# An attention stage on one Trainium2 core: values behind every pair's scores, and exponentials, statistics and factors in other places of the engines' orders

## The chip, the cores and the metric

The kernel runs on one core of a Trainium2 chip. The metric is the device time of one execution in microseconds (us). The kernel before has a median of 752.41 us over three runs (750.1 to 752.62). One more execution was profiled.

## What is computed

Four residual blocks over x of shape (4, 512, 512), each on a layer-normalised x: a routed gated unit with weights from the context (expert by token id), a mixture of eight experts with the two best kept, attention against the context, and a dense layer with eight low-rank experts. The change lies in the attention alone:

```python
def _L1_xattn_ref(q, k, v, gamma):
    B, Dq, Lq = q.shape
    Dv, Lk = (v.shape[-2], v.shape[-1])
    h = N_HEAD
    ...
    qk = jnp.einsum('bhdq,bhdl->bhql', qh, kh) * scale
    sm = jax.nn.softmax(qk, axis=-1)
    ret = jnp.einsum('bhql,bhdl->bhdq', sm, vh)
    return gamma * ret.reshape(B, Dv, Lq)
...
x = x + jnp.tanh(g_ffn[0]) * _L0_ffn_ref(...)
x = x + jnp.tanh(g_xattn[1]) * _L1_xattn_ref(_layernorm(x, axis=-1), ctx_2048, ctx_2048, L1_xattn_gamma)
```

The rows of a batch are the feature axis of the attention here: eight heads of 64 rows each attend over 512 columns.

## The kernel before

The program is written engine by engine: each engine has its own list of instructions, carried out in the order in which the code writes them, with semaphores between the lists. No scheduler changes that order.

The 2048 rows of x are 16 tiles of 128 rows, kept on the chip in `xs`. The attention works on a tile after the other. A tile holds two heads (r = 0 and 1, 64 partitions each), and its 512 query columns are cut into four blocks of 128. A **pair** u is one block of both heads, so a tile has four pairs, and the stage 64. `step4(k, u)` is one step of an engine's list around pair u; two tiles (eight steps) are one turn of a loop, with the first and last two tiles written out.

In the step of pair u PE transposes the probabilities of pair u (`transposed`, L1572, into banks 4 and 5), makes the scores of pair u + 2 (`score`, L1558), and in every even step adds the values of the two pairs before (`values`, L1589). At the first pair of a tile it also spreads the factors of the tile before (one over the sum of the exponentials, times the gate) over 128 columns (`factors`, L1602); they are written to the bank that the values of the next tile use. ACT makes the exponentials of pair u + 1 from the scores and the row maxima, one for each head (`exponent`, L819), copies bank 4 out as transposed probabilities (`probs`, L827), copies the factors out (`factors`, L832), and makes the normalised query of the next tile (`query`, L807). DVE takes the row maxima of pair u + 1 (`score_max`, L1228), copies bank 5 out (`probs`, L1235), inverts the sums (`inverse_sums`, L1241 and L1246), multiplies values and factors (`attention`, L1255), and takes the layer norm's statistics and mean of the tile after next (`query_stats`, L1216, and `query_mean`, L1223).

POOL works beside them, a turn for each tile t: the scale and shift of the query of tile t + 2 (L527, L529, L621), the first gather of tile t + 4 and the second of tile t + 3 (L548, indirect DMAs that add the mixture's rows of the block before into `xs`), and the addition of the attention's result of tile t - 1 into `xs` (L634). SP loads keys (`kraw`) and values (`vraw`) of the tile after next.

Waits that matter here: PE's transposes of pair u wait for both exponentials of pair u and for both copies of pair u - 1 (banks 4 and 5 are free then). The values of a tile's first pair wait for the factors copy of the tile before (`inv_done`). `query_stats` of tile n waits for both gathers of tile n (`comb2`); POOL's scale of tile n waits for `query_mean` of tile n:

```python
def query_scale(t):
    n = NT1 + TT + t + 1
    inverse_deviation(slice(t % 2, t % 2 + 1), stats_ready, rstd_ready, n, DH ** -0.5)
...
for t in range(TT):
    ...
    if t + 2 < TT:
        query_scale(t + 2)
    first(t + 4)
    second(t + 3)
    if 1 <= t < TT - 1:
        add_attention(t - 1)
```

In the last two tiles the first work of the dense layer (`step3`) is mixed into the steps of pairs 61 to 65.

Of the kernel before, what the change touches and what calls it, by code (L numbers as in the profile page):

```python
# [31 lines left out]
KT = D // P  # L32
# [70 lines left out]
def program(nc, x, tok, ctx, ctxT, small, gw, w1T, b1, w2T, wall, bw, out):  # L103
    outer = ExitStack()
    with outer:
# [153 lines left out]
        first_part, attention = ExitStack(), ExitStack()  # L259
# [94 lines left out]
        def there(k, u):  # L354

            return not isinstance(k, int) or 0 <= 8 * k + u < PAIRS

        def later(k, u, n):

            return not isinstance(k, int) or 8 * k + u >= n  # L360
# [4 lines left out]
        def score_bank(u, r):  # L365
            return bank[2 * (u % 2) + r][:, :]
# [297 lines left out]
        def _(sc):  # L664
# [145 lines left out]
            def exponent(k, u, r):  # L810
                n, m = 16 * k + 2 * u + r, 2 * u + r
                j, i = m % RING, m % (4 * KT)
                if m % (2 * KT) == 0 and later(k, u, 2 * KT):
                    sc.wait_ge(s_inv, 2 * k + (m // (2 * KT) - 1))
                sc.wait_ge(s_max, n + 1)
                if later(k, u, 2):
                    for h in range(2):
                        sc.wait_ge(pT_psum[h], 8 * k + (u - 1))
                sc.activation(prob[:, j * S:(j + 1) * S], score_bank(u, r), ACT.Exp, bias=negm[:, j:j + 1],  # L819
                              accum_out=esum[:, i:i + 1]).then_inc(s_exp, 1)  # L820
# [8 lines left out]
            def factors(t):  # L829
                for r in range(2):  # L830
                    sc.wait_ge(inv_psum[r], t.i + 1)
                sc.activation(buf(inv_row, t.b), bank[7 - t.b][:, :], copy).then_inc(inv_done, 1)  # L832

            def step4(k, u):
                if there(k, u + 1):
                    exponent(k, u + 1, 0)
                if u % KT == 1 and there(k, u - 2):
                    factors(tile(k, u // KT - 1))
                if there(k, u):
                    probs(k, u)  # L840
                if there(k, u + 1):
                    exponent(k, u + 1, 1)
                if u % KT == 0 and there(k, u - KT) and there(k, u + KT):
                    query(tile(k, u // KT + 1))

# [75 lines left out]
        def _(v):  # L921
# [285 lines left out]
            def query_stats(t):  # L1207
                if isinstance(t.i, int) and t.i < PLAIN:
                    v.wait_ge(y_here[t.i][0], 16)
                    step(v.tensor_tensor(xtile(t.i), xtile(t.i), buf(yt, 2 * t.i), ALU.add))  # L1210
                    v.wait_ge(y_here[t.i][1], 16)
                    v.tensor_tensor(xtile(t.i), xtile(t.i), buf(yt, 2 * t.i + 1), ALU.add).then_inc(x_sum, 1)
                    v.wait_ge(x_sum, t.i + 1)
                else:
                    v.wait_ge(comb2[t.b], 32 * (t.r + 1 - SKIP[t.b]))
                v.bn_stats(st[:, 6 * t.b:6 * t.b + 6], xtile(t.i)).then_inc(q_stats, 1)  # L1216
# [8 lines left out]
            def score_max(k, u, r):  # L1225
                m = 2 * u + r
                v.wait_ge(s_score[r], 8 * k + (u + 1))
                v.tensor_reduce(negm[:, m % RING:m % RING + 1], score_bank(u, r), X, ALU.max, negate=True).then_inc(s_max, 1)  # L1228
# [19 lines left out]
            def attention(t):  # L1248

                for r in range(2):  # L1250
                    v.wait_ge(av_ready[r], KT * t.i + KT)
                v.wait_ge(inv_done, t.i + 1)
                if not isinstance(t.i, int) or t.i >= 2:
                    v.wait_ge(x_added, t.i - 1)
                v.tensor_tensor(buf(av, t.b), bank[6 + t.b][:, :], buf(inv_row, t.b), ALU.mult).then_inc(av_done, 1)  # L1255

            def step4(k, u):
                for r in range(2):
                    if there(k, u + 1):
                        score_max(k, u + 1, r)  # L1260
                if there(k, u):
                    probs(k, u)
                if u % KT == 1 and there(k, u - 2):
                    attention(tile(k, u // KT - 1))
                if u % KT == 3 and there(k, u):
                    inverse_sums(tile(k, u // KT))
                if u % KT == 1 and there(k, u) and there(k, u + 8):
                    query_stats(tile(k, u // KT + 2))
                if u % KT == 2 and there(k, u) and there(k, u + 8):
                    query_mean(tile(k, u // KT + 2))  # L1270

            v.memset(f32(lowT_hi[LR:P, :]), 1.0).then_inc(low_ones, 1)
# [98 lines left out]
        def _(pe):  # L1371
# [235 lines left out]
            def step4(k, u):  # L1607
                if there(k, u):
                    transposed(k, u)
                if there(k, u + 2):  # L1610
                    score(k, u + 2)
                if u % 2 == 0 and there(k, u - 2):
                    if u % KT == 0:
                        factors(tile(k, u // KT - 1))
                    values(k, u - 2)
                    values(k, u - 1)

            for u in range(-2, 8):
# [126 lines left out]
```

## Time and profile before

| | |
|---|---|
| median of three runs | 752.41 us |
| the profiled execution: its time, its span | 754.94 us, 753.2 us |
| PE busy over the span | 632.8 us (84%) |
| DVE, ACT, POOL busy over the span | 507.5, 421.9, 334.5 us |
| granted TensorE clock, mean over the span | 0.947 |
| 557.80 to 582.50 us (two tiles of attention): PE, DVE, ACT, POOL busy | 22.07, 18.18, 17.94, 11.06 us |
| the same stretch: granted TensorE clock | 1.00 (2.4 GHz) |

The span runs from the first to the last instruction of the profiled execution; its time is some 1.7 us longer. The attention takes the part from about 454 to 660 us. Busy time of PE is that of pipelined matmuls, whose ends are modelled, so two rows of PE can overlap; the distance between two starts is the better measure. A row of the timeline merges instructions that follow one another and gives the idle time ahead of it, with what ended that.

### The profile page before, as it was taken

Reading aid. Unit: us, or ns where it says so; the run is one execution under the profiler, and the core shown is the slowest. Engines: PE = TensorE matmul, PEld = TensorE weight load, DVE = VectorE, ACT = ScalarE, POOL = GpSimd, SP = SyncE. Lnnn points to the kernel's source line nnn. Section 1 sums busy time; section 2 is a strip of 40 time slices with the busy share of each in tenths; the row PEclk is TensorE's granted clock in tenths of the full one; section 3 lists DMA queues with packets and bytes.
Section 4 is the critical chain, followed back from the end, with each engine's and each line's share of the span. In section 5 each row is a group of like instructions: output and inputs, shape, how many; then the busy total and the mean of one; then the engine's idle time right before and its main releaser. Section 6 shows DMA issues by size and latency. Waiting matters only on the chain.

```text
span 753.2 us, 16672 instructions
## 1 busy us (share of the span) xinstructions
PE 632.8 (84%) x4871; PEld 484.9 (64%) x4872; DVE 507.5 (67%) x981; ACT 421.9 (56%) x886; POOL 334.5 (44%) x396
## 2 busy tenths in 40 slices
PE   2499999948537999999999926898889888779997
PEld 2388888835436788777877713656666666556775
DVE  8545555317774888888888857777777777654653
ACT  4133333313655877778777726777767767643320
POOL 4422222048256777777777625453535341232200
PEclk9999999977856999999999978999999999998999
DMA  6156666539583332323223243545344431000112
GB/s 225 56 163 215 221 218 200 170 72 140 143 323 112 112 97 98 111 88 108 96 99 112 70 137 92 100 76 100 72 98 73 94 70 43 2 1 29 56 57 84
DMA packets 34719, 83.44 MB, mean 111 GB/s; under 512 B 4413, under 2 KB 4413, under 8 KB 33918
## 3 DMA queue, kind: packets, MB, share of 16 engines
q1 hardware_dynamic: 23518, 55.24, 21.6%
q0 software_dynamic: 11168, 27.79, 17.4%
q8 instruction: 16, 0.26, 0.1%
q14 instruction: 17, 0.14, 0.1%
HBM read 59.43 MB, written 23.59 MB: 110 GB/s over the span
## 4 chain that ended last, share of the span: by engine, by line
PE 67%; DVE 10%; issue 8%; ACT 6%; POOL 5%; DMA 3%; ACTq 1%; DVEq 0%; SPq 0%; POOLq 0%
PE bank L1383 39%; PE bank L1589 7%; PE bank L1572 5%; PE bank L1535 4%; PE bank L1558 4%; PE bank L1374 4%; POOL xs L548 3%; ACT prob L819 3%; PE bank L1602 2%; PE bank L1509 1%; POOL id L385 1%; DVE hT_lo L1176 1%; DMA xs<-y_dram,row 1%; DVE st L972 1%; DVE from_e L953 1%
## 5 line engine op out<-in xcount | busy, mean ns | idle before, releaser
L588 POOL TENSOR_TENSOR w_lo<-w,w_hi 128x352 fp32r<-128x352 f32 x117 | 107.3, 946 | 51.4 <-ACT w_hi L756 51.4
L819 ACT ACTIVATE prob<-bank,negm 128x512 f32<-128x512 f32 x128 | 87.9, 688 | 34.6 <-DVE negm L1228 29.7
L1228 DVE TENSOR_REDUCE negm<-bank 128x1 f32<-128x512 f32 x128 | 81.5, 678 | 6.0 <-PE bank L1558 4.7
L1558 PE MATMUL bank<-kraw,xq 64*128 64x512 f32 x256 | 71.5, 632 | 14.0 <-ACT xq L807 14.0
L756 ACT ACTIVATE w_hi<-w 128x704 fp32r x78 | 61.8, 793 | 35.9 <-PE bank L1383 29.9
L548 POOL DMA_INDIRECT xs<-y_dram,row x42 | 66.6, 1585 | 33.6 <-DMA y_dram<-ysb 23.1
L527 POOL TENSOR_SCALAR ve<-mv 128x1 f32<-128x1 f32 x51 | 10.0, 196 | 154.7 <-DVE mv L1223 91.5
L1235 DVE COPY pT<-bank 128x512 f32<-128x512 f32 x64 | 43.9, 687 | 45.1 <-PE bank L1572 44.9
L1572 PEld LDWEIGHTS bank<-ident,prob 64*128 64x128 f32 x1024 | 37.7, 138 | 54.8 <-issue 54.8
L1572 PE MATMUL bank<-ident,prob 64*128 64x64 f32 x1024 | 45.5, 228 | 22.3 <-ACT prob L819 22.3
L1589 PEld LDWEIGHTS bank<-pT,vraw 128*64 128x64 f32 x1024 | 56.1, 137 | 11.4 <-issue 11.4
L1589 PE MATMUL bank<-pT,vraw 128*64 128x128 f32 x1024 | 62.1, 274 | 0.0
L1383 PE MATMUL bank<-w_hi,x2T_hi 128*128 128x352 f32 x156 | 55.0, 352 | 1.4 <-DVE x2T_lo L1152 1.4
L532 POOL DMA_INDIRECT xg<-x_in,tab x19 | 21.7, 1144 | 76.1 <-DVE xn L977 72.5
L1383 PE MATMUL bank<-w_lo,x2T_hi 128*128 128x352 f32 x156 | 51.3, 329 | 0.0
L1383 PE MATMUL bank<-w_hi,x2T_lo 128*128 128x352 f32 x156 | 51.2, 328 | 0.0
L1163 DVE TENSOR_TENSOR w_lo<-w,w_hi 128x512 fp32r<-128x512 f32 x78 | 50.0, 678 | 1.4 <-ACT w_hi L762 1.4
L827 ACT ACTIVATE pT<-bank 128x512 f32<-128x512 f32 x64 | 38.0, 593 | 21.2 <-PE bank L1572 21.2
L1158 DVE TENSOR_TENSOR w_lo<-w,w_hi 128x352 fp32r<-128x352 f32 x39 | 46.4, 1189 | 3.1 <-ACT w_hi L756 3.1
L762 ACT ACTIVATE w_hi<-w 128x512 fp32r x78 | 46.7, 624 | 2.1
L532 POOL DMA_INDIRECT xg<-xn_dram,tab x39 | 41.9, 1076 | 10.5 <-DVE grow L1147 4.8
L1029 DVE TENSOR_TENSOR aT_lo<-bank,aT_hi 128x512 fp32r<-128x512 f32 x19 | 13.1, 691 | 46.9 <-ACT aT_hi L688 46.9
(242 smaller groups left out, 1677.9 us busy)
## 6 DMA issues: line engine op xcount, KB each, us to landing
y_dram<-ysb SPq DMA_DIRECT2D x58, 256.0 KB, 2.0
w<-w1T_in SPq DMA_DIRECT2D x8, 704.0 KB, 4.3
craw<-ctxT_in SPq DMA_DIRECT2D x4, 1024.0 KB, 8.2
xs<-x_in SPq DMA_DIRECT2D x8, 512.0 KB, 5.0
xn_dram<-xn SPq DMA_DIRECT2D x4, 1024.0 KB, 5.0
kraw<-ctx_in SPq DMA_DIRECT2D x16, 256.0 KB, 2.5
vraw<-ctxT_in SPq DMA_DIRECT2D x16, 256.0 KB, 2.7
out<-res SPq DMA_DIRECT2D x16, 256.0 KB, 2.0
```

Source lines behind the costliest of these rows:

```text
L532: pool.indirect_dma_start(out=buf(xg, b), out_offset=None, in_=src, in_offset=bass.IndirectOffsetOnAxis(ap=table[:, i:i + 1], axis=0)).the ...
L548: pool.indirect_dma_start(out=xs[:, t * D:(t + 1) * D], out_offset=None, in_=y_dram, in_offset=bass.IndirectOffsetOnAxis(ap=row, axis=0), ...
L588: pool.tensor_tensor(buf(w1_lo, i, H2), first_weights(e, i), f32(buf(w1_hi, i, H2)), ALU.subtract).then_inc(w1_lo_pool, 1)
L756: sc.activation(w1_hi[:, i * H2:(i + 2) * H2], first_weights(e, i, 2), copy).then_inc(w1_hi_done, 1)
L762: sc.activation(buf(w2_hi, i), second_weights(e, i), copy).then_inc(w2_hi_done, 1)
L819: sc.activation(prob[:, j * S:(j + 1) * S], score_bank(u, r), ACT.Exp, bias=negm[:, j:j + 1], accum_out=esum[:, i:i + 1]).then_inc(s_exp, 1)
L1163: v.tensor_tensor(buf(w2_lo, i), second_weights(e, i), f32(buf(w2_hi, i)), ALU.subtract).then_inc(w2_lo_done, 1)
L1228: v.tensor_reduce(negm[:, m % RING:m % RING + 1], score_bank(u, r), X, ALU.max, negate=True).then_inc(s_max, 1)
L1383: ins = pe.matmul(dst, a, b, start=start and n == 1, stop=stop and n == 3 * len(pairs))
L1558: pe.matmul(score_bank(u, r), xq[head(r), t.b * D + i * P:t.b * D + (i + 1) * P], kraw[head(r), t.b * D:(t.b + 1) * D], start=True, stop=T ...
L1572: ins = pe.transpose(bank[4 + h][:, (r * KT + i) * DH:(r * KT + i + 1) * DH], prob[head(h), p:p + P], ident[head(h), head(h)])
L1589: ins = pe.matmul(bank[6 + t.b][head(r), q * P:(q + 1) * P], vraw[:, v:v + DH], pT_of(u, r, i), start=i == 0, stop=i == KT - 1)
```

## The change

On PE, `values` of pair u - 1 follow the scores in every step, where before two pairs' values followed in every even step. On ACT, both exponentials of pair u + 1 stand ahead of the factors copy and of the copy of pair u; before, the second stood behind that copy. On DVE, the statistics of the query move from behind the copy of a tile's pair 1 to ahead of the copy of pair 0, the mean from behind the copy of pair 2 to behind that of pair 1, and the product of values and factors from behind the copy of pair 1 to ahead of that of pair 2. No instruction is added or removed.

```diff
             def step4(k, u):
                 if there(k, u + 1):
                     exponent(k, u + 1, 0)
+                    exponent(k, u + 1, 1)
                 if u % KT == 1 and there(k, u - 2):
                     factors(tile(k, u // KT - 1))
                 if there(k, u):
                     probs(k, u)
-                if there(k, u + 1):
-                    exponent(k, u + 1, 1)
                 if u % KT == 0 and there(k, u - KT) and there(k, u + KT):
                     query(tile(k, u // KT + 1))
...
                 for r in range(2):
                     if there(k, u + 1):
                         score_max(k, u + 1, r)
+                if u % KT == 0 and there(k, u) and there(k, u + 8):
+                    query_stats(tile(k, u // KT + 2))
+                if there(k, u - KT) and u % KT == (2 if there(k, u) else 1):
+                    attention(tile(k, u // KT - 1))
                 if there(k, u):
                     probs(k, u)
-                if u % KT == 1 and there(k, u - 2):
-                    attention(tile(k, u // KT - 1))
                 if u % KT == 3 and there(k, u):
                     inverse_sums(tile(k, u // KT))
                 if u % KT == 1 and there(k, u) and there(k, u + 8):
-                    query_stats(tile(k, u // KT + 2))
-                if u % KT == 2 and there(k, u) and there(k, u + 8):
                     query_mean(tile(k, u // KT + 2))
...
                 if there(k, u + 2):
                     score(k, u + 2)
-                if u % 2 == 0 and there(k, u - 2):
+                if there(k, u - 1):
                     if u % KT == 0:
                         factors(tile(k, u // KT - 1))
-                    values(k, u - 2)
                     values(k, u - 1)
```

PE, from the first step of a loop turn. `prob` are the probabilities, `kraw` and `xq` keys and query, `inv` the factors, `pT` and `vraw` transposed probabilities and values. Before:

```order
L1572 MATMUL bank<-ident,prob 128x64 x16
L1558 MATMUL bank<-kraw,xq 128x512 x2
L1596 REGISTER_ALU
L1598 REGISTER_ALU
L1602 MATMUL bank<-ident,inv 64x128 x8
L1585 REGISTER_ALU
L1589 MATMUL bank<-pT,vraw 64x128 x16
L1563 REGISTER_ALU
L1566 REGISTER_ALU
L1572 MATMUL bank<-ident,prob 128x64 x16
L1558 MATMUL bank<-kraw,xq 128x512 x2
```

The same place now:

```order
L1571 MATMUL bank<-ident,prob 128x64 x16
L1557 MATMUL bank<-kraw,xq 128x512 x2
L1595 REGISTER_ALU
L1597 REGISTER_ALU
L1601 MATMUL bank<-ident,inv 64x128 x8
L1588 MATMUL bank<-pT,vraw 64x128 x8
L1562 REGISTER_ALU
L1565 REGISTER_ALU
L1571 MATMUL bank<-ident,prob 128x64 x16
L1557 MATMUL bank<-kraw,xq 128x512 x2
L1580 ISA
L1588 MATMUL bank<-pT,vraw 64x128 x8
```

The run of 16 values matmuls has become two of 8, one in each step, and the second of them, that of a tile's first pair, holds the wait for the factors copy (L1580).

ACT, from the query at a tile's first pair on. `inv_row` is the factors copy, `pT` the copy of transposed probabilities. Before:

```order
L807 ACTIVATE xq<-xs,shift,rstd 128x512
L815 REGISTER_ALU
L819 ACTIVATE prob,esum<-bank,negm 128x512
L832 ACTIVATE inv_row<-bank 128x512
L823 REGISTER_ALU
L826 REGISTER_ALU
L827 ACTIVATE pT<-bank 128x512
L815 REGISTER_ALU
L819 ACTIVATE prob,esum<-bank,negm 128x512
```

The same place now:

```order
L807 ACTIVATE xq<-xs,shift,rstd 128x512
L815 REGISTER_ALU
L819 ACTIVATE prob,esum<-bank,negm 128x512
L815 REGISTER_ALU
L819 ACTIVATE prob,esum<-bank,negm 128x512
L832 ACTIVATE inv_row<-bank 128x512
L823 REGISTER_ALU
L826 REGISTER_ALU
L827 ACTIVATE pT<-bank 128x512
```

The second exponential has moved ahead of both copies, and the factors copy is now third behind the query.

DVE, from the product of values and factors (before) or the statistics (now) to the mean. `negm` are the row maxima, `st` and `mv` statistics and mean. Before:

```order
L1255 TENSOR_TENSOR av<-bank,inv_row 128x512
L1215 REGISTER_ALU
L1216 ISA
L1216 BN_STATS st<-xs 128x6
L1227 REGISTER_ALU
L1228 TENSOR_REDUCE negm<-bank 128x1 x2
L1234 REGISTER_ALU
L1235 COPY pT<-bank 128x512
L1219 REGISTER_ALU
L1221 REGISTER_ALU
L1223 BN_AGGR mv<-st 128x2
```

Now:

```order
L1215 BN_STATS st<-xs 128x6
L1230 REGISTER_ALU
L1233 REGISTER_ALU
L1234 COPY pT<-bank 128x512
L1226 REGISTER_ALU
L1227 TENSOR_REDUCE negm<-bank 128x1 x2
L1233 REGISTER_ALU
L1234 COPY pT<-bank 128x512
L1218 REGISTER_ALU
L1220 REGISTER_ALU
L1222 BN_AGGR mv<-st 128x2
```

Between statistics and mean there was one pair of row maxima and one copy; now there are two copies and one pair of maxima, and the statistics stand ahead of the copy of the tile's first pair.

## Rows read from the trace of the kernel before

**Rows 1.** Waits, 484 to 640 us: who waited for whom, total, times, longest.

```profile
PE bank L1572 <- ACT prob L819: 16.6, 25, 0.9
```

**Rows 2.** Timeline of PE, one tile: start, length, instruction, times, idle time before.

```profile
543.91 0.71 PE L1572 MATMUL bank<-ident,prob 64*128 64x64 f32 x16 [0.62 <-ACT prob L819]
...
545.47 1.09 PE L1602 MATMUL bank<-ident,inv 128*64 128x128 f32 x16
546.40 1.92 PE L1589 MATMUL bank<-pT,vraw 128*64 128x128 f32 x32
548.24 0.71 PE L1572 MATMUL bank<-ident,prob 64*128 64x64 f32 x16
...
550.49 0.71 PE L1572 MATMUL bank<-ident,prob 64*128 64x64 f32 x16 [0.62 <-ACT prob L819]
...
552.04 1.97 PE L1589 MATMUL bank<-pT,vraw 128*64 128x128 f32 x32
553.94 0.71 PE L1572 MATMUL bank<-ident,prob 64*128 64x64 f32 x16
```

**Rows 3.** Timeline of DVE, the same tile, from the copy of pair 1.

```profile
549.02 0.69 DVE L1235 COPY pT<-bank 128x512 f32<-128x512 f32 x1 [2.19 <-PE bank L1572]
...
550.23 0.68 DVE L1216 BATCH_NORM_STATS2 st<-xs 128x6 f32 x1
550.83 1.27 DVE L1228 TENSOR_REDUCE negm<-bank 128x1 f32<-128x512 f32 x2
552.01 0.68 DVE L1235 COPY pT<-bank 128x512 f32<-128x512 f32 x1
552.61 0.17 DVE L1223 BATCH_NORM_AGGREGATE mv<-st 128x2 f32<-128x6 f32 x1
```

**Rows 4.** Timeline of POOL behind that mean: two gathers, the addition of the attention.

```profile
554.24 1.62 POOL L548 DMA_INDIRECT xs<-y_dram,row  x1 [0.16 <-issue]
556.16 1.58 POOL L548 DMA_INDIRECT xs<-y_dram,row  x1 [0.30 <-issue]
557.15 1.90 POOL L634 TENSOR_TENSOR xs<-xs,av 128x512 f32<-128x512 f32 x1
```

**Rows 5.** The instructions of L548, all 42: from issue to landing.

```profile
DMA to landing us min/median/max: 4.7/5.2/6.2
```

**Rows 6.** Timeline of ACT, the same tile: exponential, factors copy, exponentials.

```profile
546.66 0.69 ACT L819 ACTIVATE prob<-bank,negm 128x512 f32<-128x512 f32 x1
...
547.33 0.60 ACT L832 ACTIVATE inv_row<-bank 128x512 f32<-128x512 f32 x1
...
549.48 0.68 ACT L819 ACTIVATE prob<-bank,negm 128x512 f32<-128x512 f32 x1
...
551.53 0.69 ACT L819 ACTIVATE prob<-bank,negm 128x512 f32<-128x512 f32 x1 [1.28 <-DVE negm L1228]
```

**Rows 7.** Timelines of DVE and POOL: the scaling of the reciprocal with and without an addition beside it.

```profile
555.56 0.26 DVE L1246 TENSOR_SCALAR inv<-esum,tgg 128x8 f32<-128x8 f32 x1
...
617.36 1.67 DVE L1246 TENSOR_SCALAR inv<-esum,tgg 128x8 f32<-128x8 f32 x1
...
617.12 1.87 POOL L634 TENSOR_TENSOR xs<-xs,av 128x512 f32<-128x512 f32 x1
```

**Rows 8.** Timeline of PE: transposes of pairs 4, 52, 60 and 62, first product of the dense part.

```profile
469.94 0.71 PE L1572 MATMUL bank<-ident,prob 64*128 64x64 f32 x16 [1.27 <-ACT prob L819]
...
617.99 0.71 PE L1572 MATMUL bank<-ident,prob 64*128 64x64 f32 x16 [0.62 <-ACT prob L819]
...
642.64 0.71 PE L1572 MATMUL bank<-ident,prob 64*128 64x64 f32 x16 [0.53 <-ACT prob L819]
...
649.12 0.71 PE L1572 MATMUL bank<-ident,prob 64*128 64x64 f32 x16 [0.53 <-ACT prob L819]
...
662.82 0.70 PE L1383 MATMUL bank<-xfT_hi,w_hi 128*72 128x512 f32 x1 [2.07 <-DVE xfT_lo L1297]
```

**Rows 9.** Timeline of DVE in the ramp: the mean of tile 2.

```profile
466.05 0.17 DVE L1223 BATCH_NORM_AGGREGATE mv<-st 128x2 f32<-128x6 f32 x1
```

## The prediction

> **What bounds the kernel now.** I read the chain of waits of the attention stretch first, then one tile of it engine by engine. PE's longest wait there is for the exponentials: 25 waits in the twelve and a half tiles of the window, 16.6 us [rows 1]. PE's own row of one tile shows where they fall: the transposes of the even pairs, at 543.91 and 550.49, each start after 0.62 us of idle, the odd ones start behind values without a gap [rows 2]. The reason stands in the order on ACT: the second exponential of a pair (549.48) is behind the copy of the pair before, and that copy can only run once PE has transposed. So in the steps without values PE goes transposes, scores, then waits for transposes, copy, exponential. A tile takes 12.34 us: from 469.94 to 617.99 are twelve tiles, 148.05 us [rows 8]. DVE and POOL are never named as what PE waits for, so what they do is hidden today; whether it stays hidden is the question here.
>
> **Part 1: values behind every score, exponentials together.** PE's work in a step is then transposes and scores, 1.55 us (550.49 to 552.04), and half of the values run of 1.90 us (552.04 to 553.94), 0.95; the broadcast of the factors adds 0.93 once a tile [rows 2]. A tile without any wait is 4 x 2.50 + 0.93 = 10.93 us, 1.41 less than now. The second exponential no longer waits for a copy, and the 0.95 us of values stand between the scores and the next transposes, so the direct wait goes. Breaking a values run in two adds starts that the trace does not show; I bound that by 0 and 0.1 us a step and take 0.
>
> **Part 2: the statistics of the query, earlier on DVE.** The statistics of tile n now stand ahead of pair 0's copy out of PSUM, where before they stood behind pair 1's copy; the mean stands directly behind pair 1's copy, where before there was another pair of row maxima and a copy. The statistics wait for the second gathered add into that tile's rows. That add is on POOL behind the scale of the tile before, and this waits for that tile's mean on DVE. So there is a loop: statistics, mean, POOL's scale and two gathers, landing, next statistics. From the start of a mean (552.61) to the start of the second gather (556.16) are 3.55 us [rows 3, 4]; a landing takes 4.7 to 6.2 us from there, 5.2 in the median, which I take [rows 5]. Mean to next statistics is thus 8.75 us. Now the mean follows the statistics by 2.38 us (550.23 to 552.61), 11.13 in all, 1.2 less than a tile: hidden. In the new order the way on DVE is longer even if nothing waits: statistics 0.60, copy of pair 0 0.60, two row maxima 1.18, copy of pair 1 0.60, by the starts in [rows 3], 2.98 us. The loop needs 2.98 + 8.75 = **11.73 us a tile**, more than PE's 10.93. The statistics will therefore wait on DVE, and with them all that is queued behind: the copy of pair 0, for which PE's next transposes wait, and the row maxima of pair 2.
>
> The Trainium skill (DMA: Bandwidth & Descriptors, section Anatomy of one DMA, SWDGE path) fits such a transfer as about 2.0 us and its bytes at 436 GB/s; for 256 KB that is 2.6 us, an estimate by that page, and the loop would then be shorter than PE's work. No gather that adds landed in under 4.7 us here [rows 5], so the sum goes by the row; the page's case is the first rival.
>
> **Part 3: the factors copy behind both exponentials.** The values of pair 0 of a tile wait for this copy, which empties their bank. Let the statistics start at s. The maxima of pair 2 begin at s + 1.20 and end with the second at s + 2.47 [rows 3]. An exponential starts 0.06 us behind its maximum (maxima from 550.83, two in 1.27, exponential at 551.53), so the first is at s + 1.90, the second 0.70 later, and the factors 0.67 behind that (546.66 to 547.33), 0.60 long [rows 3, 6]: done at s + 3.87. With 0.2 us to PE (an estimate, some three times DVE to ACT's 0.06) values start at s + 4.08 and the transposes of pair 2 at s + 5.03; PE alone would have them about 0.9 earlier. Then PE runs through: transposes of pair 1 of the next tile at s + 5.03 + 3 x 2.50 + 0.93 = s + 13.46. Its copy on DVE starts 0.78 later (548.24 to 549.02), the mean 0.60 behind: s + 14.84, and 8.75 later the statistics two tiles on [rows 2, 3]. That is 23.59 us for two tiles, **11.80 a tile**, just over the 11.73 of the loop on DVE alone. I take 11.80.
>
> **The sum, against the profiled execution.** In the ramp the mean of tile 2 comes at about 463.7 instead of 466.05 [rows 9] (row maxima of pair 1, two adds and statistics, copy, maxima, copy), and pair 4 starts about 0.2 us earlier than 469.94. The statistics of tile 3 then stand ready on DVE about 2 us before their rows land, at 463.7 + 8.75 = 472.45; pair 8 starts at 472.45 + 5.03 + 2 x 2.50 = 482.5, so this tile takes 12.8 us. Eleven tiles at 11.80 bring pair 52 to 612.3, against 617.99: 5.7 us gained [rows 8]. The last statistics run there. That tile still takes 11.80, the next has no such wait and takes 10.93, so pair 60 starts at 635.0 against 642.64: 7.6 gained. From there to pair 62 are 6.48 us now (to 649.12), and 2 x 2.50 + 0.93 = 5.93 then: 0.6 more. The dense part from 662.82 on is the same instructions; I give it nothing, with the first exponentials in place earlier as a possible small gain. In all 8.2 us: 754.94 becomes 746.7 for the profiled execution, which stands 2.5 us over the median of the three runs; against the median **752.41 - 8.2 = 744.2 us**. Less than half of the 19.7 us of a run without any wait (rival 1). Own range: a landing in 4.7 us shortens both loops (11.48 a tile, 3.3 us more gain), in 6.2 lengthens them by 0.5 a tile (6.5 us less); split values cost up to 3 us: 740 to 750.
>
> **Rivals.**
> (1) *The landing does not bind.* The gathers land in well under 4 us once they are issued elsewhere in the tile. Then the loop is below 10.93 and the gain is 1.41 x 14 tiles = 19.7: 732 us. Against: 4.7 is the least of 42. Here another place would count. The reciprocal's scaling on DVE took 1.67 us at 617.36 beside POOL's add of 617.12, and 0.26 at 555.56 without one [rows 7]. POOL's add begins 4.54 us behind a mean (557.15) [rows 3, 4], which in a tile of 10.93 us is just where that scaling now falls; being held there puts the factors copy and the values some 0.4 us late, 12 x 0.4 = 4.8: 736.5. The Trainium skill (SBUF, State Buffer, section Who interferes with whom) has the two engines share a port pair as an exclusive lock for a whole instruction; the 1.67 us agrees. In my forecast there is about 1 us of slack at that place, and it costs nothing. Chance 0.13.
> (2) *Nothing is left.* If landings are as long as the longest row, 6.2 us [rows 5], a tile takes 12.30, as today, and only the ends gain: 750.7, within 749 to 756. This is the change that does not do what it says: PE's wait for exponentials replaced by one of the same size for DVE's copy. Chance 0.12.
> (3) *Slower.* The waiting statistics hold DVE, and each further 1 us of landing costs 0.5 us in each of eleven tiles and 1 in the first, 6.5. From 7.1 us on the kernel is over 0.5% slower; at 7.5 us it takes 759. For it: nearer DMA issues, since the tile's loads of keys and values move against the gathers. Against: both loads still start in the first half of a tile, while the second gather is issued about 5 us behind pair 1's transposes. Chance 0.08.
>
> **How the numbers follow.** The forecast has 0.67. A measurement tells this kernel from no change at about 0.5%, 3.8 us: 748.6 and 756.2. Faster are the forecast and rival 1, 0.80; the same 0.12; slower 0.08. From 735 to 751 the range holds the forecast, half of rival 1 and half of rival 2.
>
> **What would show it.** Right: on DVE the statistics in the loop preceded by 1 to 2 us of idle, ended by the gather's DMA; no PE wait for exponentials of even pairs, but one ahead of pair 0's values for the factors copy and perhaps one ahead of pair 1's transposes; tiles of about 11.8 us from 482 on, and the last two shorter. Wrong: statistics without idle and tiles near 11 us (rival 1), or a landing well over 5.4 us (rivals 2, 3).

## The result, and the profile after

The changed kernel takes 747.37 us in the median of six runs (746.06 to 749.09), the kernel before 752.38 in six: ratio 0.994, interval 0.9924 to 0.9955. That is 5.0 us less, where 8.2 were forecast. The profiled execution of the changed kernel takes 746.06 us, its span is 744.3 us, its granted clock 0.948 (0.947 before); of the 8.9 us between the two profiled executions 2.85 lie ahead of the attention's first transposes (458.65 us before, 455.80 after), where both kernels have the same instructions. Some 1.5 us lie behind the attention, in the dense part, again with the same instructions (90.4 us at a granted clock of 0.93 before, 88.8 at 0.95 after). The 4.5 us between are the attention's.

First some of the waits of the changed kernel from 484 to 632 us (who waited for whom: total, times, longest):

```profile
ACT prob L819 <- DVE negm L1227: 38.3, 37, 3.9
...
DVE st L1215 <- DMA xs<-y_dram,row: 11.4, 10, 1.5
...
PE bank L1588 <- issue: 7.8, 11, 0.9
...
PE bank L1571 <- ACT pT L827: 0.7, 1, 0.7
```

PE's 16.6 us for exponentials [rows 1] are gone. In their place the statistics of the query (L1215) wait on DVE in ten tiles for the gathered rows, 1.1 us each, and PE's values (L1588) stand still up to 0.9 us once a tile. That wait is listed under "issue", without an engine; it falls on the values of a tile's first pair, which wait for the factors copy. One tile shows how these hang together. DVE, timeline (start, length, instruction, idle time ahead of it):

```profile
507.98 0.69 DVE L1215 BATCH_NORM_STATS2 st<-xs 128x6 f32 x1 [1.33 <-DMA xs<-y_dram,row]
508.60 0.67 DVE L1234 COPY pT<-bank 128x512 f32<-128x512 f32 x1
509.19 1.28 DVE L1227 TENSOR_REDUCE negm<-bank 128x1 f32<-128x512 f32 x2
510.38 0.68 DVE L1234 COPY pT<-bank 128x512 f32<-128x512 f32 x1
510.98 0.17 DVE L1222 BATCH_NORM_AGGREGATE mv<-st 128x2 f32<-128x6 f32 x1
...
519.69 0.69 DVE L1215 BATCH_NORM_STATS2 st<-xs 128x6 f32 x1 [1.02 <-DMA xs<-y_dram,row]
```

POOL, the second gather behind that mean; ACT, the factors copy; PE, the values that wait for it and the step behind:

```profile
514.53 1.60 POOL L548 DMA_INDIRECT xs<-y_dram,row  x1 [0.30 <-issue]
```

```profile
511.24 0.59 ACT L832 ACTIVATE inv_row<-bank 128x512 f32<-128x512 f32 x1
```

```profile
511.94 1.09 PE L1588 MATMUL bank<-pT,vraw 128*64 128x128 f32 x16 [0.94 <-issue]
512.96 0.71 PE L1571 MATMUL bank<-ident,prob 64*128 64x64 f32 x16
...
514.52 1.09 PE L1588 MATMUL bank<-pT,vraw 128*64 128x128 f32 x16
515.54 0.71 PE L1571 MATMUL bank<-ident,prob 64*128 64x64 f32 x16
```

The loop can be read off from the starts: statistics to mean 3.00 us (507.98 to 510.98), mean to second gather 3.55 (to 514.53), gather to next statistics 5.16 (to 519.69). The statistics hold the copy of pair 0 and the row maxima of pair 2 behind them; so the exponentials, the factors copy and the values come late. The factors copy ends at 511.83, and the values start at 511.94, after 0.94 us in which PE stood idle. A step in which nothing waits takes 2.58 us (512.96 to 515.54).

PE's transposes of pairs 0, 4, 8, 12, 52, 56, 60 and 62, and the first product of the dense part, against [rows 8]:

```profile
455.80 1.11 PE L1571 MATMUL bank<-ident,prob 64*128 64x64 f32 x16 [0.61 <-ACT prob L819]
...
468.66 0.71 PE L1571 MATMUL bank<-ident,prob 64*128 64x64 f32 x16
...
480.25 0.71 PE L1571 MATMUL bank<-ident,prob 64*128 64x64 f32 x16
...
494.08 0.71 PE L1571 MATMUL bank<-ident,prob 64*128 64x64 f32 x16
...
613.79 0.71 PE L1571 MATMUL bank<-ident,prob 64*128 64x64 f32 x16
...
624.98 0.71 PE L1571 MATMUL bank<-ident,prob 64*128 64x64 f32 x16
...
636.17 0.71 PE L1571 MATMUL bank<-ident,prob 64*128 64x64 f32 x16
...
642.20 0.71 PE L1571 MATMUL bank<-ident,prob 64*128 64x64 f32 x16
...
655.47 0.45 PE L1382 MATMUL bank<-xfT_hi,w_hi 128*72 128x512 f32 x1 [2.06 <-DVE xfT_lo L1296]
```

From pair 12 to pair 52 ten tiles take 119.71 us, 11.97 each, where they took 12.35. The last two take 11.19 each. Two tiles stand out: the first, 12.86 us (11.29 before), and that of pairs 8 to 11, 13.83. From the first transposes to the dense part the attention takes 199.67 us against 204.17 before, 4.5 us less; this is the part of the difference that lies where the kernels differ.

### The profile page after: what moved, and what is told of

Same layout as the page of the kernel before. It is cut to its first block, busy times and chain, and to the rows that moved or that the text cites. A ratio compares the mean times of both kernels' runs of the same rounds, so it can differ in the third digit from the quotient of the medians.

```text
span 744.3 us, 16666 instructions
## 1 busy us (share of the span) xinstructions
PE 636.0 (85%) x4871; PEld 482.5 (65%) x4872; DVE 514.1 (69%) x981; ACT 420.3 (56%) x886; POOL 335.2 (45%) x396
## 4 chain that ended last, share of the span: by engine, by line
PE 71%; DVE 11%; issue 6%; POOL 6%; DMA 4%; ACT 2%; DVEq 0%; ACTq 0%; SPq 0%; POOLq 0%
PE bank L1382 39%; PE bank L1588 8%; PE bank L1557 8%; PE bank L1571 5%; PE bank L1534 4%; PE bank L1373 4%; POOL xs L548 3%; PE bank L1601 2%; DMA xs<-y_dram,row 2%; POOL id L385 1%; PE bank L1508 1%; DVE hT_lo L1175 1%; DVE st L971 1%; DVE from_e L952 1%; DVE c_lo L377 1%
## 5 line engine op out<-in xcount | busy, mean ns | idle before, releaser
L1588 PEld LDWEIGHTS bank<-pT,vraw 128*64 128x64 f32 x1024 | 56.0, 137 | 44.4 <-issue 34.4
L548 POOL DMA_INDIRECT xs<-y_dram,row x42 | 66.6, 1585 | 33.6 <-DMA y_dram<-ysb 23.1
L1588 PE MATMUL bank<-pT,vraw 128*64 128x128 f32 x1024 | 69.5, 278 | 8.1 <-issue 8.1
L1028 DVE TENSOR_TENSOR aT_lo<-bank,aT_hi 128x512 fp32r<-128x512 f32 x19 | 13.1, 692 | 47.0 <-ACT aT_hi L688 47.0
L1151 DVE TENSOR_TENSOR x2T_lo<-bank,x2T_hi 128x512 fp32r<-128x512 f32 x39 | 27.0, 692 | 25.5 <-ACT x2T_hi L766 25.5
```

Source lines behind the costliest of these rows:

```text
L548: pool.indirect_dma_start(out=xs[:, t * D:(t + 1) * D], out_offset=None, in_=y_dram, in_offset=bass.IndirectOffsetOnAxis(ap=row, axis=0), ...
L1588: ins = pe.matmul(bank[6 + t.b][head(r), q * P:(q + 1) * P], vraw[:, v:v + DH], pT_of(u, r, i), start=i == 0, stop=i == KT - 1)
```

## The experiments

The kernels ran in three groups, e, f and g, each on one chip beside the kernel before (medians there 751.72, 751.63 and 752.46 us); kernels of different groups are compared by their ratios. "A tile" is the mean of the ten tiles from pair 12 to pair 52, by the starts of PE's transposes in that kernel's trace.

| kernel | PE | ACT | DVE | gathers first | median us | ratio to before (interval) | a tile us |
|---|---|---|---|---|---|---|---|
| the kernel before | old | old | old | no | 752.38 | 1 | 12.35 |
| the changed kernel | new | new | new | no | 747.37 | 0.994 (0.9924 to 0.9955) | 11.97 |
| g1_values_only | new | old | old | no | 741.24 | 0.9858 (0.9834 to 0.9881) | 11.58 |
| f4_exponentials_only | old | new | old | no | 743.35 | 0.9895 (0.9877 to 0.9912) | 11.63 |
| g2_dve_only | old | old | new | no | 755.21 | 1.0036 (1.002 to 1.0051) | 12.50 |
| f1_dve_as_before | new | new | old | no | 741.42 | 0.9864 (0.9848 to 0.988) | 11.52 |
| g3_before_gathers_first | old | old | old | yes | 753.35 | 1.0005 (0.999 to 1.002) | 12.35 |
| g4_exponentials_and_gathers | old | new | old | yes | 742.58 | 0.9869 (0.9847 to 0.989) | 11.63 |
| f3_values_in_twos | old | new | new | yes | 735.92 | 0.9797 (0.978 to 0.9813) | 11.27 |
| e2_gathers_first | new | new | new | yes | 735.68 | 0.9795 (0.977 to 0.982) | 11.19 |
| e1_stats_late | new | new | statistics and mean old, product new | no | 746.72 | 0.9926 (0.9901 to 0.9951) | 12.02 |
| e7_split_later | new | new | new | no | 746.39 | 0.9927 (0.9906 to 0.9949) | 12.06 |
| e8_ramp | new | new | new, first tile late | no | 748.61 | 0.9959 (0.9942 to 0.9976) | 12.02 |
| f2_longer | new | new | new | no, later | 765.44 | 1.0196 (1.0175 to 1.0217) | 13.46 |

**Does the loop set the tile, or the wait for the factors copy?** `e1_stats_late` puts statistics and mean back behind the copies of pairs 1 and 2, and leaves the product ahead of pair 2's copy. The factors copy is then no longer behind a DVE that waits.

```diff
-                if u % KT == 0 and there(k, u) and there(k, u + 8):
-                    query_stats(tile(k, u // KT + 2))
...
                 if u % KT == 1 and there(k, u) and there(k, u + 8):
+                    query_stats(tile(k, u // KT + 2))
+                if u % KT == 2 and there(k, u) and there(k, u + 8):
                     query_mean(tile(k, u // KT + 2))
```

> The changed kernel with the query's statistics behind the copy of pair 1 and the mean behind the copy of pair 2, as before the change; PE's, ACT's and the product's new places are kept. Theory (the loop statistics, mean, gather, landing sets the tile): the loop on DVE is 2.4 us plus 8.7, 11.1, just under a tile of PE's work without waits, 11.19 us by the changed kernel's tiles of pairs 52 to 60. So no wait of the statistics for the gather, no wait of pair 0's values for the factors, tiles of 11.2 to 11.4 us against 12.0, about 8 us; the ramp's first pairs gain some 1.5 more. 735 to 740 us against 747.4. Rival (the wait of the values for the factors copy stands behind both exponentials whatever the statistics do): 0.4 to 0.9 us a tile stay, 743 to 747.

The expected gain did not come: the time is the changed kernel's, and lies in the rival's range. DVE's timeline says why:

```profile
546.39 0.69 DVE L1215 BATCH_NORM_STATS2 st<-xs 128x6 f32 x1 [1.03 <-DMA xs<-y_dram,row]
...
548.19 0.68 DVE L1254 TENSOR_TENSOR av<-bank,inv_row 128x512 f32<-128x512 f32 x1
...
549.38 0.17 DVE L1222 BATCH_NORM_AGGREGATE mv<-st 128x2 f32<-128x6 f32 x1
...
558.22 0.69 DVE L1215 BATCH_NORM_STATS2 st<-xs 128x6 f32 x1 [0.77 <-DMA xs<-y_dram,row]
```

The product, left at its new place, now stands between statistics and mean, so the way on DVE is 2.99 us again, and the loop 11.83 (546.39 to 558.22). In the mean of ten turns it is 12.02; one of them took 12.82, as its second gather lay 6.28 us ahead of the next statistics, where the others have 5.3 to 5.6. PE's wait for the factors copy is gone from these ten tiles, and a wait of its transposes for ACT's copy stands in its place, 6.9 us in nine tiles:

```profile
549.79 0.71 PE L1571 MATMUL bank<-ident,prob 64*128 64x64 f32 x16 [0.67 <-ACT pT L827]
```

So the rival's wait, that of the values, did not stay, and a tile still takes 12.02. A wait that goes away inside a loop of the same length gives nothing back; another takes its place.

**The loop broken.** `e2_gathers_first` issues POOL's two gathers ahead of the scale, which waits for the mean; they then no longer wait for the mean of their own turn.

```diff
-                if t + 2 < TT:
-                    query_scale(t + 2)
                 first(t + 4)
                 second(t + 3)
+                if t + 2 < TT:
+                    query_scale(t + 2)
```

> The changed kernel with POOL's two gathers issued ahead of the query's scale, so that they no longer wait for a mean; DVE's order is the changed one. Theory: the gather lands well before the statistics and the wait on DVE (1.0 to 1.5 us a tile) is gone. Tiles of 11.2 to 11.6 us, the remainder being pair 0's values behind the factors copy; 738 to 743 us. The ramp stays as slow as in the changed kernel. Rival 1 (the landing only moves, contention with keys and values): the wait stays, 747. Rival 2 (PE or DVE sets 12 us by work): 747 with no wait for the DMA.

It took 735.68 us, under the range expected. On DVE the statistics wait for nothing:

```profile
501.28 0.68 DVE L1215 BATCH_NORM_STATS2 st<-xs 128x6 f32 x1
...
512.08 0.68 DVE L1215 BATCH_NORM_STATS2 st<-xs 128x6 f32 x1
```

On PE no instruction from one tile's pair 1 to the next tile's waits:

```profile
503.96 0.71 PE L1571 MATMUL bank<-ident,prob 64*128 64x64 f32 x16
...
515.16 0.71 PE L1571 MATMUL bank<-ident,prob 64*128 64x64 f32 x16
```

These are 11.20 us, PE's own work; the wait for the factors copy has gone too, with the wait of DVE's statistics. This kernel is faster than the changed one and the one before; of all here only `f3_values_in_twos` below is as fast.

**The loop stretched.** `f2_longer` adds five fills of a 128 x 128 tile on POOL between scale and gathers; nothing else depends on them.

```diff
                     query_scale(t + 2)
+                for _ in range(5):
+                    step(pool.memset(iota_i[:, :], 0))
                 first(t + 4)
```

> The changed kernel with five small memsets of a dead table on POOL between the query's scale and the two gathers, some 1 to 1.4 us by 0.2 us each. Theory A (the way statistics, mean, gather, landing on DVE and POOL alone sets the tile): from about 0.2 us on every us of it lengthens every tile by a whole us, so tiles of 12.8 to 13.2 and 757 to 762 us. Theory B (the two-tile loop through the factors copy sets it): half a us a us, 12.4 to 12.7 and 752 to 756. Rival (the landing does not matter): 747.

DVE, and POOL's second gather in the same turn:

```profile
540.58 0.69 DVE L1217 BATCH_NORM_STATS2 st<-xs 128x6 f32 x1 [1.13 <-DMA xs<-y_dram,row]
...
543.57 0.17 DVE L1224 BATCH_NORM_AGGREGATE mv<-st 128x2 f32<-128x6 f32 x1
...
553.94 0.69 DVE L1217 BATCH_NORM_STATS2 st<-xs 128x6 f32 x1 [1.13 <-DMA xs<-y_dram,row]
```

```profile
548.69 1.58 POOL L548 DMA_INDIRECT xs<-y_dram,row  x1 [0.30 <-issue]
```

Mean to second gather is 5.12 us instead of 3.55, 1.57 more; a tile is 13.46 instead of 11.97, 1.49 more. A us more in the loop costs 0.95 us in every tile, not half a us: theory A. The time lies above its range, as the fills put the gather off by 1.57 us where 1 to 1.4 were expected.

**The parts alone.** DVE's old order in the changed kernel (`f1_dve_as_before`), and one engine's edit alone in the kernel before: PE's (`g1_values_only`), ACT's (`f4_exponentials_only`), DVE's (`g2_dve_only`). Each is one hunk of the diff shown ahead of the prediction: the one on `values` for g1, on `exponent` for f4, on `query_stats`, `query_mean` and `attention` for g2. For f1 that last one is taken back:

```diff
-                if u % KT == 0 and there(k, u) and there(k, u + 8):
-                    query_stats(tile(k, u // KT + 2))
-                if there(k, u - KT) and u % KT == (2 if there(k, u) else 1):
-                    attention(tile(k, u // KT - 1))
                 if there(k, u):
                     probs(k, u)
+                if u % KT == 1 and there(k, u - 2):
+                    attention(tile(k, u // KT - 1))
...
                 if u % KT == 1 and there(k, u) and there(k, u + 8):
+                    query_stats(tile(k, u // KT + 2))
+                if u % KT == 2 and there(k, u) and there(k, u + 8):
                     query_mean(tile(k, u // KT + 2))
```

> The changed kernel with DVE's whole order as before the change: product, statistics, then one pair of maxima and one copy, then the mean. In e1 the product still stood between statistics and mean (2.99 us by its trace, so its loop was 11.8 and its tiles 11.9: the wait for the factors went, the tile did not). Here the way from statistics to mean is 2.38 us, the loop 2.38 + 8.75 = 11.13, just under PE's 11.19. Theory (the loop sets the tile): tiles of 11.2 to 11.4 us, hardly a wait for the gather; 736 to 739 us. Rival (something else on DVE or ACT sets 11.9 us whenever the gathers are late): tiles of 11.8 to 12, 745 to 747.

> The kernel before with PE's edit alone: values of one pair behind every score; ACT and DVE as before. Theory A (what counts is the distance between a pair's transposes on PE and the second exponential behind the copy): the copy and the second exponential end some 2.2 us behind a pair's transposes, which a step of PE with its values (2.58) covers; the loop of statistics and mean stays short (11.13): tiles of 11.2 to 11.4 us, 736 to 740 us. Rival (as where the exponentials alone were moved, small waits for ACT remain because DVE's product and statistics stand ahead of the row maxima): tiles of 11.5 to 11.7, 741 to 744. Rival 2 (values alone replace one wait by another): tiles over 12, 748 and more.

> The kernel before with the exponentials' new place alone. Theory (the second exponential behind the copy was the wait, and nothing else is needed): the idle of 0.62 us ahead of the even transposes shrinks to 0 to 0.1, and the loop with DVE's old order is 11.13 us, so tiles of 11.1 to 11.4 and 735 to 739 us. Rival (without the values in between another wait of the same length follows): tiles of 12.0 to 12.4, 749 to 752.

> The kernel before with DVE's edit alone: statistics ahead of pair 0's copy, mean behind pair 1's copy, product ahead of pair 2's copy. Theory A (the loop grows from 11.13 to 11.73 and stays below the 12.34 that PE and ACT need): no change, 750 to 754 us, no long wait of the statistics for a DMA. Rival (the moved border work makes copies or maxima later on an order that already waits for ACT): slower than 755 us.

PE's edit alone and ACT's alone each gain more than the whole change, about 10.7 us (0.9858 of 752.46) and 7.9 (0.9895 of 751.63); both together (f1) are no better than PE's alone. Either edit removes most of the same wait: the second exponential comes before the copy, or PE has values to do until it is there. All three are slower than their theories had them, with tiles of 11.5 to 11.6; g1 falls in its rival's range, f1 and f4 between theory and rival. In f4 what is left is PE's wait for ACT's copy (L827), 4.9 us in 21 waits from 494 to 601 us. In g1 PE waits for the exponentials ahead of one pair in four. On DVE product and statistics stand there between the copy of pair 1 and the row maxima of pair 3, for which these exponentials wait:

```profile
557.93 0.71 PE L1572 MATMUL bank<-ident,prob 64*128 64x64 f32 x16 [0.39 <-ACT prob L819]
```

```profile
553.86 0.68 DVE L1255 TENSOR_TENSOR av<-bank,inv_row 128x512 f32<-128x512 f32 x1
554.46 0.68 DVE L1216 BATCH_NORM_STATS2 st<-xs 128x6 f32 x1
555.05 1.27 DVE L1228 TENSOR_REDUCE negm<-bank 128x1 f32<-128x512 f32 x2
```

DVE's edit alone is slightly slower, 1.0036 (1.002 to 1.0051), in its rival's range. The expectation fell that a loop of 11.73 us would stay hidden below the 12.34 that PE and ACT need. DVE's timeline:

```profile
546.74 0.69 DVE L1216 BATCH_NORM_STATS2 st<-xs 128x6 f32 x1 [1.28 <-DMA xs<-y_dram,row]
...
550.05 0.17 DVE L1223 BATCH_NORM_AGGREGATE mv<-st 128x2 f32<-128x6 f32 x1
...
558.93 0.69 DVE L1216 BATCH_NORM_STATS2 st<-xs 128x6 f32 x1 [0.74 <-DMA xs<-y_dram,row]
...
562.30 0.69 DVE L1235 COPY pT<-bank 128x512 f32<-128x512 f32 x1 [0.89 <-PE bank L1572]
562.91 0.17 DVE L1223 BATCH_NORM_AGGREGATE mv<-st 128x2 f32<-128x6 f32 x1
```

From statistics to mean it takes 3.31 us here and 3.98 in the turn behind, 3.64 in the mean of nine turns, not 2.98: between them stands the copy of pair 1, which waits up to 0.9 us for PE's transposes of pair 1. With PE's and ACT's old orders PE still waits for exponentials (12.5 us in 17 waits from 494 to 601 us). With 3.55 and a landing of 5.37 that makes 12.56; a tile took 12.50. A loop through an engine that itself waits is longer than the sum of its instructions.

**Is it the gathers' place or DVE's order?** `g3_before_gathers_first` and `g4_exponentials_and_gathers` put e2's edit into the kernel before and into f4; `f3_values_in_twos` is e2 with PE's old order of values.

> The kernel before with the two gathers ahead of the scale on POOL (the edit that took 11 us from the changed kernel). Theory A (in the kernel before the gathers are hidden): no change, 750 to 753 us, tiles of 12.3. Rival (earlier gathers help by themselves, whatever the order): under 748 us.

> The kernel before with both exponentials ahead of the copies on ACT and the gathers ahead of the scale on POOL; PE and DVE as before. Theory A (the gathers bind only with DVE's new order, so with DVE's old order their place is worth nothing): as with the exponentials alone, tiles of 11.6, 742 to 745 us. Rival (the gathers' place counts here too): 735 to 738 us, as the whole change with the gathers first.

> e2_gathers_first with PE's values back in runs of two pairs in every even step. What is asked is whether the values behind every pair's scores are needed for the gain, or only the exponentials ahead of the copy. With the exponentials early, the even transposes wait only for the copies of the odd pair: 0.75 us to the copy, 0.60, 0.2, so 1.6 us behind the odd transposes instead of 2.25, as long as transposes and scores take there anyway. Theory: tiles of 10.9 to 11.1 us (no start of a second values run, 0.08 us a step), 731 to 734 us against 735.7. Rival (values must cover the copies): the even transposes wait 0.3 to 0.7 us, tiles of 11.4 to 12.3, 738 to 750.

With DVE's old order the gathers' place is worth nothing (g3 1.0005; g4 and f4 both take 11.63 a tile, and their intervals overlap). With DVE's new order it is worth 11 us (e2 against the changed kernel). So the gathers bind only with DVE's new order, as theory A of both expectations had it. Once they do not bind, DVE's new order gains: 11.27 a tile in f3 against 11.63 in g4, which differ by it alone. And values behind every score then gain nothing that can be measured (f3 735.92, e2 735.68; f3 missed its expectation of 731 to 734 by a little).

**The two odd tiles.** In the tile of pairs 8 to 11 DVE's scaling of the reciprocal, POOL's splitting of a weight beside it and PE's broadcast that waits for it:

```profile
479.29 3.29 DVE L1245 TENSOR_SCALAR inv<-esum,tgg 128x8 f32<-128x8 f32 x1
```

```profile
479.27 3.27 POOL L645 TENSOR_TENSOR w_lo<-wraw,w_hi 128x1168 fp32r<-128x1168 f32 x1
```

```profile
482.71 1.09 PE L1601 MATMUL bank<-ident,inv 128*64 128x128 f32 x16 [0.83 <-DVE inv L1245]
```

`e7_split_later` moves this splitting eleven turns on, behind the scale.

```diff
-                if t == 2:
-                    pool.wait_ge(w_hi_done, 3)
-                    pool.tensor_tensor(w_lo[:, w_half(1)], wraw[:, w_half(1)], f32(w_hi[:, w_half(1)]), ALU.subtract).then_inc(w_lo_done, 1)
                 if t + 2 < TT:
                     query_scale(t + 2)
+                if t == TT - 3:
+                    pool.wait_ge(w_hi_done, 3)
+                    pool.tensor_tensor(w_lo[:, w_half(1)], wraw[:, w_half(1)], f32(w_hi[:, w_half(1)]), ALU.subtract).then_inc(w_lo_done, 1)
```

> The changed kernel with POOL's split of the second half of the dense weights (3.3 us) moved from ahead of tile 2 to behind the scale of the last query, with no gather behind it. Theory (POOL's split held DVE's scaling of the reciprocal for 3.29 us in the tile of pairs 8 to 11, which took 13.83 us where the others take 12.0): that tile takes about 12.0, and the kernel 1.5 to 2 us less, 745.5; nothing else changes. Rival (the tile is long for another reason, as the build-up of the statistics' lag): the tile stays at 13 to 13.8 us, 747.4.

```profile
480.70 0.92 DVE L1245 TENSOR_SCALAR inv<-esum,tgg 128x8 f32<-128x8 f32 x1
...
484.36 0.69 DVE L1215 BATCH_NORM_STATS2 st<-xs 128x6 f32 x1 [1.55 <-DMA xs<-y_dram,row]
```

The tile goes from 13.83 to 12.84 us, between the 12.0 of the theory and the 13 of its rival: the splitting was about half of what made it long. The scaling still takes 0.92 us, up to the end of POOL's addition (L634, from 479.70 to 481.58), and the statistics then wait for their rows again, 1.55 us. In the kernel's time one such us does not show (0.9927, with an interval that overlaps the changed kernel's).

For the first tile I suspected the early statistics. `e8_ramp` puts them behind pair 1's copy there.

```diff
+                ramp = isinstance(k, int) and k == 0 and u < KT
-                if u % KT == 0 and there(k, u) and there(k, u + 8):
+                if u % KT == 0 and there(k, u) and there(k, u + 8) and not ramp:
                     query_stats(tile(k, u // KT + 2))
...
                 if u % KT == 1 and there(k, u) and there(k, u + 8):
+                    if ramp:
+                        query_stats(tile(k, u // KT + 2))
                     query_mean(tile(k, u // KT + 2))
```

> The changed kernel, but in the very first tile the statistics of tile 2 stand behind the copy of pair 1. Theory (the two additions and the statistics of tile 2 ahead of the first copy hold PE for about 1.5 us in the ramp, and the clock, still at half in that stretch, stays at half for longer): pair 0's to pair 4's transposes take about 11.3 us instead of 12.86, with the granted clock at 1.0 after the first scores; 745.5 to 746. Rival (the clock in the ramp rises at a time of its own): 12.5 to 12.9 us and 747.4.

The gain did not come (748.61 us, where the theory had 745.5 to 746). The first tile took 11.55 us, as the theory had it, but the next two 13.33 and 13.46: pair 12 started 38.34 us after pair 0, against 38.28 in the changed kernel. What the first tile's length goes with is the granted clock. Windows of 4 us (length, PE busy, granted clock, DMA share, GB/s), first the changed kernel, then g3, which is the kernel before but for the place of the gathers:

```profile
456.00:460.00 4.00, 3.35 (x32) 0.50 0.44 66
460.00:464.00 4.00, 4.00 (x46) 0.66 0.16 22
```

```profile
456.00:460.00 4.00, 3.39 (x34) 0.50 0.53 75
460.00:464.00 4.00, 3.32 (x34) 0.86 0.72 95
```

and e2:

```profile
456.00:460.00 4.00, 2.04 (x28) 1.00 0.81 112
```

The first two have the lower level (0.50, 1.2 GHz) to 460 us, and first tiles of 12.86 and 12.48; e2, with the same early statistics as the changed kernel, has the upper one (1.00, 2.4 GHz) from 456 us on and a first tile of 11.32. So the long first tile comes with and without the change; what makes the clock rise earlier or later stays open. Over all fourteen executions, the kernel before among them (0.76, 11.29 us): where the granted clock from 456 to 460 us was 0.50 to 0.60, the first tile took 12.42 to 13.07 us (eight executions), and where it was 0.76 to 1.00, 11.17 to 11.55 (six, e8 with 1.00 one of them).

## Why the prediction came out as it did

The direction was right, the time lies within the range, and the waits that it named are in the trace. The gain was 5.0 us instead of 8.2. Two steps missed: the work of a PE step was taken some 0.07 us too short (part 1), and the loop taken to set the tile, that of part 3, with half a us a tile for each us of landing, is not the one that sets it: DVE's loop of part 2 does, at 12.0 us and with a whole us for each (part 3, and rivals 2 and 3).

- **Part 1.** The wait of the even pairs for exponentials goes (16.6 us to none). "I bound that by 0 and 0.1 us a step and take 0": a step takes 2.58 us, not 2.50, so a tile without waits is 11.19, not 10.93. This term was mis-sized. It cost little here, as another loop binds; with it rival 1 comes to 752.4 - 14 x 1.15 = 736 instead of 732 (by its own figures 752.4 - 19.7 = 732.7), and e2, where nothing binds but PE, took 735.7.
- **Part 2.** Statistics to mean 2.98 us foreseen, 3.00 in the tile shown; mean to next statistics 8.75 foreseen, 8.71 there. Over the ten turns from 483.68 to 603.66 us the three legs are 3.11, 3.55 and 5.33 in the mean. The landing was taken 0.13 too short, and in some turns the copy of pair 1 waits up to 0.3 us for PE, another 0.13. Hence 12.0 where the sum had 11.73 for this loop.
- **Part 3.** From the statistics at s the values were forecast at s + 4.08, the transposes of pair 2 at s + 5.03; they are at s + 3.96 and s + 4.98. The loop through the factors copy exists, but e1 shows that taking PE's wait for it away alone gains nothing, since the loop on DVE is as long; f2 shows which of the two sets the tile. By the prediction's own terms DVE's loop is the longer one as soon as a landing takes 0.14 us more than 5.2 (11.73 + 0.14 against 11.80 + 0.07). With the 0.13 us more that the landing measured, part 3's loop would be 11.86, and DVE's legs of part 2 come to 12.0.
- **The sum**, by the trace's landmarks. The first tile took 1.8 us more than the 11.1 forecast; this goes with the clock of that execution, as e2 and g3 show, and not with the change. Pair 4 to 12 took 25.4 us, not 24.6: the tile of 12.8 came, but one tile later than forecast, and with 1 us more by POOL's splitting. The ten tiles took 1.7 us more (11.97, not 11.80). The last two took 0.35 less than the 22.7: the last statistics do not wait, since in that turn POOL has one gather, not two. Behind pair 60 the gain was 0.9, not 0.6. In all 1.8 + 0.8 + 1.7 - 0.35 - 0.3 = 3.65 us less gain than 8.2: the 4.5 of the traces. As 1.8 of it belongs to one execution, it is partly luck that the 4.5 come so near to the 5.0 of the medians.
- **Rival 1** said that DVE would be held by POOL's addition at the reciprocal, 0.4 us late in each tile. In the changed kernel the scaling ends with the addition in ten tiles, but it takes 0.28 to 0.58 us there instead of 0.23, and in e2, where the landing does not bind, it takes 0.23 in nearly every tile. So e2's 735.7 us lie near the 736.5 of this rival for another reason, the longer step of PE. The long hold came once, by the larger splitting (3.29 us), which the sum did not have. The Trainium skill (SBUF, State Buffer, section Who interferes with whom) has the engine that comes first keep the port pair for its whole instruction; 3.29 us beside POOL's 3.27 agrees. In e1, f1 and f4 the scaling's row starts ahead of the addition's and it was held all the same; there the measurement decides. In f1, f4, g1 and e1 the addition holds the scaling once, in the tile of pairs 52 to 55, for 1.93 to 2.51 us; that tile takes 12.2 to 13.1 us there, and the ten-tile means of the table do not contain it.
- **Rivals 2 and 3** priced a longer landing at 0.5 us a tile for each us, by the loop of part 3. f2 shows 0.95. With a landing of 6.2 us part 2's own loop gives 12.73 us a tile, not 12.30, which is more than the kernel before takes. The 1.57 us of f2 cost some 19 us in all (1.0196 against 0.994 of 752.4), so the 8.8 us from 747.4 up to the bound of 756.2 are some 0.7 us: a landing of about 6.1 us, inside the range of the rows, where the text has 7.1. The slower side was nearer than its 0.08 says. The upper end of the range has the same wrong price, and at its lower end a landing of 4.7 us gives 11.55 us a tile by part 3, not 11.48 (the 3.3 us of gain belong to 11.55).

What the prediction did not see is that the change gives away a part of its own gain: DVE's part turns the ten us of PE's and ACT's parts together (f1) into 5.0. It summed the change as a whole and priced no part without the others.

## What to carry to other kernels

When an edit moves the two ends of a chain that runs round several engines, add up the whole loop (here statistics, mean, scale, gathers, landing) before counting gains elsewhere, and include the waits inside it: here nearly all of a us added to it was paid in every turn. Price each part of a combined change by itself; here one of three hunks took away half of what the others gave, and moving two transfers ahead of a wait on the same engine that they do not need made it a gain. An order that is worth nothing in one kernel (the gathers first, in the kernel before) can decide the next.

## What the runs showed of the hardware

A scaling of 128 x 8 numbers on DVE that takes 0.23 us by itself took 3.29 beside a POOL subtraction of 3.27 that started 0.02 us earlier. In f2 it took 1.84 to 1.91 us in ten tiles beside additions of 1.88 to 1.91 that started up to 0.09 us earlier, and once 4.46, beside an addition and the subtraction behind it. In e1, f1 and f4 its row starts 0.60, 0.09 and 0.09 us ahead of the addition's, with a gather still under way on POOL, and it lasted to the addition's end all the same (2.51, 2.00 and 1.99 us). The median time from issue to landing of the gathers was 5.1 to 5.3 us in all fourteen kernels, wherever they were issued, and the least 4.7 or 4.8; the longest of 42 was 6.1 to 7.6 us. The granted clock was 1.00 from 456 us on in e2 and 0.66 still from 460 to 464 in the changed kernel, at the same stage of the same work; the stage's first tile was 11.32 us in the one and 12.86 in the other.
